# A macaron transformer block on one core: VectorE takes the low part of K one addition sooner in three rounds of its twelve

## The chip, the cores and the metric

The kernel runs on one core of one Trainium2 chip. The metric is the device time of one execution in microseconds (us), and lower is better. Times of the trace are microseconds from the first instruction of one profiled execution.

## The reference, cut to what matters

```python
x = x + 0.5 * ffn(layernorm(x), w_up, w_down)        # ternary weights, gelu
x = x + attention(layernorm(x), Wq, Wk, Wv, Wo)
x = x + 0.5 * ffn(layernorm(x), w_up, w_down)

# attention: 2048 tokens of width 128, 16 heads of 64
q, k, v = x @ Wq.T, x @ Wk.T, x @ Wv.T
sim = 50 * tanh((q @ k.T) / 8 / 50)
sim = where(causal, sim, finfo.min)
out = (softmax(sim) @ v) @ Wo.T
```

Everything is float32. The attention between the two feed-forward parts takes nearly all of the time.

## The kernel before, in words

The 16 heads are handled as 8 pairs. The 2048 queries are cut into 4 chunks of 512, and the keys into 16 tiles of 128. A **unit** is one tile of keys against one chunk of queries for both heads of a pair. Under the causal mask a pair has 36 units: 0 to 14 belong to chunk 3, 15 to 25 to chunk 2, 26 to 32 to chunk 1, and 33 to 35 to chunk 0. The first three of each chunk touch the diagonal and are masked. Three units make a **round**, so a pair has 12 rounds. Rounds 5 to 16 (the last five belong to the next pair) are the body of a hardware loop that runs 7 times; what comes before it and after it is written out. Rounds 12 to 16 therefore have the orders 0 to 4.

In a round the engines do this, each in its own written order, tied together by semaphores:

- TensorE (PE) forms the scores of the next round's three units (L522), then a side job, then the products of probabilities with V for this round's units ("attend", L544), then perhaps a second side job.
- ScalarE (ACT) applies tanh to the scores (L755, tile `clamped`) and the exponential (L776, tile `probs`). Between the tanh instructions it copies a new K or Q out of PSUM, rounded to the high part (L698).
- GpSimd (POOL) multiplies the diagonal units by the mask (L881), and adds the probabilities of two units of a pair, 8 and 20, to the running sum `psums` (L888).
- VectorE (DVE) adds the probabilities of the other units to `psums` (L1122; a copy, L1120, for the first unit of a chunk), and takes the results of the side jobs out of PSUM.

A **side job** is a small matmul job for this pair or the next: "K", "Q" and "V" project a chunk, "den" sums a chunk's denominators over the partitions (L500), "out" multiplies with Wo (L505), and "WT" and "WoT" turn weights. `JOBS` gives each a place: 2g stands behind the scores of round g, and 2g+1 behind its attends. All of them use one PSUM bank, so TensorE waits ahead of each side job until VectorE has taken the one before it:

```python
pe.wait_ge(side_taken, base + i)                                  # job(), L436
```

Taking a K or a Q means computing its low part, bank minus high part, once ScalarE has copied the high part (L1037, L1038). Both write under the one line L1038; the trace calls the tile of K `K`.

VectorE's order in a round is a word of `VECTOR_ORDER`. A digit is the addition of that unit of the round, A is the taking of the job of place 2g, and B that of the job of place 2g+1. The additions form a chain by the semaphore `summed`, in the order of the units. The places concerned here are 12 (K of chunk 3) and 13 ("out" of chunk 3) in round 6, 16 (K of chunk 2) and 17 (V of chunk 2) in round 8, and 24 (K of chunk 0) and 25 ("out" of chunk 1) in round 12. They are called K 3, out 3, K 2, V 2, K 0 and out 1 below.

Of the kernel before, what the change touches and what calls it, by code (L numbers as in the profile page):

```python
# [33 lines left out]
def bass_macaron_block(nc: bass.Bass, x, wq, wk, wv, wo, w_up, w_down, out):  # L34
# [31 lines left out]


    VECTOR_ORDER = ["01A2B"] * GROUPS
    VECTOR_ORDER[0] = "0A1B2"
    VECTOR_ORDER[5] = "0AB12"  # L70
    VECTOR_ORDER[9] = "0A1B2"
    VECTOR_ORDER[11] = "0AB12"

# [1181 lines left out]
```

## Time and profile before

| | us |
|---|---|
| median of 3 runs | 714.68 (714.62 to 714.83) |
| the profiled execution's own time | 715.3 |
| its span, first to last instruction | 713.6 |
| TensorE busy in the span | 690.7 |
| ScalarE busy | 600.0 |
| VectorE busy | 579.2 |
| GpSimd busy | 172.8 |

The profiled execution took 0.6 us longer than the median of the runs, and 1.7 us of it lie outside of its span. The mean granted TensorE clock was 0.993 of full speed. An engine's busy time leaves out its waits on semaphores; TensorE's counts matmuls with modelled ends.

### The profile page before, as it was taken

Reading aid. Unit: us, or ns where it says so; the run is one execution under the profiler, and the core shown is the slowest. Engines: PE = TensorE matmul, PEld = TensorE weight load, DVE = VectorE, ACT = ScalarE, POOL = GpSimd, SP = SyncE. Lnnn points to the kernel's source line nnn. Section 1 sums busy time; section 2 is a strip of 40 time slices with the busy share of each in tenths; the row PEclk is TensorE's granted clock in tenths of the full one; section 3 lists DMA queues with packets and bytes.
Section 4 is the critical chain, followed back from the end, with each engine's and each line's share of the span. In section 5 each row is a group of like instructions: output and inputs, shape, how many; then the busy total and the mean of one; then the engine's idle time right before and its main releaser. Section 6 shows DMA issues by size and latency. Waiting matters only on the chain. (4 is left out here: it accounts for less than half of the span.)

```text
span 713.6 us, 13990 instructions
## 1 busy us (share of the span) xinstructions
PE 690.7 (97%) x4786; PEld 378.5 (53%) x4786; DVE 579.2 (81%) x882; ACT 600.0 (84%) x524; POOL 172.8 (24%) x143
## 2 busy tenths in 40 slices
PE   8988999999999999999999999999999999999997
PEld 7864445454554455454545455445545454544577
DVE  6977787988789678978798878967897879889885
ACT  5775888889888998889888988899888998899752
POOL 2322131411212211313141121221131314115221
PEclk9999999999999999999999999999999999999989
DMA  3000000000000000000000000000000000000001
GB/s 104 12 2 0 1 16 2 1 2 15 0 0 0 4 11 0 0 4 11 0 0 0 15 0 0 0 4 11 0 0 4 0 0 0 0 1 0 1 9 52
DMA packets 9526, 5.01 MB, mean 7 GB/s; under 512 B 672, under 2 KB 9376, under 8 KB 9504
## 3 DMA queue, kind: packets, MB, share of 16 engines
q1 hardware_dynamic: 8832, 4.20, 2.1%
q10 hardware_dynamic: 672, 0.52, 0.2%
q8 instruction: 13, 0.21, 0.1%
q14 instruction: 9, 0.07, 0.0%
HBM read 3.67 MB, written 1.05 MB: 7 GB/s over the span
## 5 line engine op out<-in xcount | busy, mean ns | idle before, releaser
L1122 DVE TENSOR_TENSOR psums<-psums,probs 128x1024 f32<-128x1024 f32 (+3 forms) x268 | 294.7, 1100 | 30.5 <-ACT probs L776 21.4
L755 ACT ACTIVATE clamped<-psum 128x2048 f32<-128x2048 f32 (+2 forms) x200 | 262.6, 1337 | 59.8 <-PE psum L522 56.4
L776 ACT ACTIVATE probs<-clamped 128x3072 f32<-128x3072 f32 (+3 forms) x136 | 256.0, 1917 | 11.0 <-ACT clamped L755 8.7
L544 PE MATMUL psum<-probs,V 128*64 128x512 f32 (+3 forms) x1280 | 251.7, 529 | 4.1 <-DVE V L1061 2.5
L522 PE MATMUL psum<-Qs,K 64*128 64x512 f32 (+3 forms) x1920 | 221.2, 373 | 0.0
L522 PEld LDWEIGHTS psum<-Qs,K 64*128 64x128 f32 x1920 | 161.7, 185 | 65.9 <-issue 35.4
L881 POOL TENSOR_TENSOR probs<-probs,causal 128x256 f32<-128x256 f32 (+1 forms) x96 | 104.7, 1116 | 300.9 <-ACT probs L776 300.9
L544 PEld LDWEIGHTS psum<-probs,V 128*64 128x64 f32 x1280 | 89.1, 137 | 157.4 <-issue 146.2
L888 POOL TENSOR_TENSOR psums<-psums,probs 128x1024 f32<-128x1024 f32 x16 | 38.2, 2385 | 166.2 <-DVE psums L1122 166.2
L441 PE MATMUL psum<-xaT,WT 128*64 128x512 f32 x256 | 68.7, 616 | 0.9 <-DVE xaT L1066 0.9
L1120 DVE COPY psums<-probs 128x1024 f32<-128x1024 f32 x31 | 38.9, 1254 | 11.3 <-POOL probs L881 11.1
L1105 DVE TENSOR_TENSOR yT<-psum,yT 128x512 f32<-128x512 f32 x32 | 22.1, 689 | 25.7 <-PE psum L505 25.7
L447 PEld LDWEIGHTS psum<-WT,xaT 128*64 128x64 f32 x512 | 30.0, 140 | 20.7 <-issue 13.5
L505 PE MATMUL psum<-OT,WoT 128*64 128x512 f32 x128 | 33.8, 605 | 5.4 <-DVE K L1038 5.1
L447 PE MATMUL psum<-WT,xaT 128*64 128x128 f32 x512 | 34.7, 278 | 1.0
L1061 DVE COPY V<-psum 128x512 f32<-128x512 f32 x32 | 22.1, 689 | 14.8 <-PE psum L447 14.8
L419 PE MATMUL psum<-w_dn_t,probs 128*128 128x128 f32 x256 | 32.6, 284 | 0.3 <-DVE w_dn_t L996 0.3
L500 PE MATMUL psum<-psums,ones 128*64 128x512 f32 x120 | 32.4, 618 | 0.0
L419 PEld LDWEIGHTS psum<-w_dn_t,probs 128*128 128x128 f32 x256 | 31.2, 199 | 1.9 <-issue 1.0
L661 ACT ACTIVATE probs<-psum 128x512 f32<-128x512 f32 x32 | 16.9, 604 | 16.4 <-PE psum L396 16.4
L1088 DVE STREAM_TRANSPOSE den_t<-psum 128x512 f32<-128x512 f32 x32 | 22.8, 712 | 8.3 <-PE psum L500 8.3
L1038 DVE TENSOR_TENSOR Qs<-psum,Qs 128x512 fp32r<-128x512 f32 x32 | 22.0, 689 | 6.5 <-ACT Qs L698 6.4
(111 smaller groups left out, 432.7 us busy)
## 6 DMA issues: line engine op xcount, KB each, us to landing
X<-in_L_attn_x_dram SPq DMA_DIRECT2D x4, 256.0 KB, 5.2
out_dram<-X SPq DMA_DIRECT2D x4, 256.0 KB, 2.3
raw_qkv<-in_L_attn_Wq_dram SPq DMA_DIRECT2D x8, 64.0 KB, 1.8
raw_qkv<-in_L_attn_Wk_dram SPq DMA_DIRECT2D x8, 64.0 KB, 1.9
raw_qkv<-in_L_attn_Wv_dram SPq DMA_DIRECT2D x8, 64.0 KB, 1.9
raw_o<-in_L_attn_Wo_dram SPq DMA_DIRECT2D x8, 64.0 KB, 1.9
w_up_nat<-in_L_ffn_w_up_dram ACTq DMA_DIRECT2D x1, 256.0 KB, 3.9
w_dn_nat<-in_L_ffn_w_down_dram ACTq DMA_DIRECT2D x1, 256.0 KB, 4.7
```

What stands on the lines that cost most here:

```text
L419: last = pe.matmul(Y(k, r)[:, P * t:P * (t + 1)], h[:, r % 2, f, P * t:P * (t + 1)], w_dn_t[:, f, :], start=(f == 0), stop=(f == FT - 1))
L441: last = pe.matmul(bank[half, :], WT[:, "QKV".index(kind), half], xaT[:, cols], start=True, stop=True)
L447: last = pe.matmul(bank[half, P * t:P * (t + 1)], tokens[:, half], WT[:, "QKV".index(kind), :], start=True, stop=True)
L505: last = pe.matmul(bank[half, :], WoT[:, half], OT[:, rank[c] % 2, :], start=True, stop=True)
L522: last = pe.matmul(S(u % G)[:, a, col:col + width], K1[rows, kp, P * jt:P * (jt + 1)], Qs[rows, qp, CH * c + q:CH * c + q + width], start= ...
L544: last = pe.matmul(o, V[:, jt, DH * a:DH * (a + 1)], probs[:, u % PBUF, a, col:col + width], start=first, stop=last_one)
L755: act.activation(clamped[:, u % CBUF:u % CBUF + n, :, off:CH], banks[:, :, :, off:CH], ACT.Tanh, scale=SCALE / SOFTCLAMP).then_inc(clamp_d ...
L776: act.activation(probs[:, u % PBUF:u % PBUF + n, :, off:CH], clamped[:, u % CBUF:u % CBUF + n, :, off:CH], ACT.Exp, scale=SOFTCLAMP).then_ ...
L881: pool.tensor_tensor(tile, tile, keep, ALU.mult).then_inc(masked, 1)
L888: pool.tensor_tensor(total, total, probs[:, u % PBUF, :, :], ALU.add).then_inc(summed, 1)
L1120: dve.tensor_copy(total, new).then_inc(summed, 1)
L1122: dve.tensor_tensor(total, total, new, ALU.add).then_inc(summed, 1)
```

## The change

Three words of VectorE's order are changed. The new word of order 0 moves the taking of K 0 ahead of the first addition of round 12, and those of orders 6 and 8 move the taking of K 3 and of K 2 ahead of the second addition of their rounds. The words of the written-out rounds before the loop are given elsewhere, and `LAST_ORDER`, copied from `VECTOR_ORDER` and used for rounds 5 to 11 after the loop, sets its own words 6 and 8 and does not use word 0. So the change acts in the loop alone, three times in each of its 7 passes. No instruction is added or taken away, and no other engine's order is altered.

```diff
     VECTOR_ORDER = ["01A2B"] * GROUPS
-    VECTOR_ORDER[0] = "0A1B2"
+    VECTOR_ORDER[0] = "A01B2"
     VECTOR_ORDER[5] = "0AB12"
+    VECTOR_ORDER[6] = VECTOR_ORDER[8] = "0A12B"
     VECTOR_ORDER[9] = "0A1B2"
     VECTOR_ORDER[11] = "0AB12"
```

In the changed kernel every line behind the diff has a number higher by one. VectorE in round 6, before (L1122 adds units 18 and 19; unit 20 is GpSimd's; L1105 takes out 3):

```order
L1122 TENSOR_TENSOR psums<-psums,probs 128x1024 [waits summed]
L1114 REGISTER_ALU
L1116 REGISTER_ALU [waits exp_done]
L1122 TENSOR_TENSOR psums<-psums,probs 128x1024 [waits summed]
L1049 REGISTER_ALU
L1052 REGISTER_ALU [waits side_done]
L1037 REGISTER_ALU [waits scored]
L1038 TENSOR_TENSOR K<-psum,K 128x512 [waits high_copied]
L1049 REGISTER_ALU
L1105 TENSOR_TENSOR yT<-psum,yT 128x512 [waits side_done]
```

VectorE in round 6, changed:

```order
L1123 TENSOR_TENSOR psums<-psums,probs 128x1024 [waits summed]
L1050 REGISTER_ALU
L1053 REGISTER_ALU [waits side_done]
L1038 REGISTER_ALU [waits scored]
L1039 TENSOR_TENSOR K<-psum,K 128x512 [waits high_copied]
L1115 REGISTER_ALU
L1117 REGISTER_ALU [waits exp_done]
L1123 TENSOR_TENSOR psums<-psums,probs 128x1024 [waits summed]
L1050 REGISTER_ALU
L1106 TENSOR_TENSOR yT<-psum,yT 128x512 [waits side_done]
```

The low part of K 3 with its three waits now stands between the additions of units 18 and 19; the addition of unit 19, after which GpSimd may add unit 20, stands behind it.

VectorE in round 8, before (L1122 adds unit 25, L1120 copies unit 26, the first of chunk 1, L1061 takes V 2):

```order
L1122 TENSOR_TENSOR psums<-psums,probs 128x1024 [waits summed]
L1049 REGISTER_ALU
L1052 REGISTER_ALU [waits side_done]
L1037 REGISTER_ALU [waits scored]
L1038 TENSOR_TENSOR K<-psum,K 128x512 [waits high_copied]
L1112 REGISTER_ALU
L1116 REGISTER_ALU [waits masked]
L1120 COPY psums<-probs 128x1024 [waits summed]
L1049 REGISTER_ALU
L1061 COPY V<-psum 128x512 [waits pv_done,side_done]
```

VectorE in round 8, changed:

```order
L1053 REGISTER_ALU [waits side_done]
L1038 REGISTER_ALU [waits scored]
L1039 TENSOR_TENSOR K<-psum,K 128x512 [waits high_copied]
L1115 REGISTER_ALU
L1117 REGISTER_ALU [waits exp_done]
L1123 TENSOR_TENSOR psums<-psums,probs 128x1024 [waits summed]
L1113 REGISTER_ALU
L1117 REGISTER_ALU [waits masked]
L1121 COPY psums<-probs 128x1024 [waits summed]
L1050 REGISTER_ALU
L1062 COPY V<-psum 128x512 [waits pv_done,side_done]
```

The addition of unit 25 now stands behind the low part of K 2, directly ahead of the copy of unit 26, whose place ahead of V 2 is the same.

VectorE in round 12, before (L1120 copies the next pair's unit 0, the two L1122 of 768 and 256 elements add its unit 1, L1105 takes out 1):

```order
L1120 COPY psums<-probs 128x1024 [waits summed]
L1049 REGISTER_ALU
L1052 REGISTER_ALU [waits side_done]
L1037 REGISTER_ALU [waits scored]
L1038 TENSOR_TENSOR K<-psum,K 128x512 [waits high_copied]
L1112 REGISTER_ALU
L1116 REGISTER_ALU [waits masked]
L1122 TENSOR_TENSOR psums<-psums,probs 128x2x384 [waits summed]
L1116 REGISTER_ALU
L1122 TENSOR_TENSOR psums<-psums,probs 128x2x128 [waits summed]
L1049 REGISTER_ALU
L1105 TENSOR_TENSOR yT<-psum,yT 128x512 [waits side_done]
```

VectorE in round 12, changed:

```order
L1053 REGISTER_ALU [waits side_done]
L1038 REGISTER_ALU [waits scored]
L1039 TENSOR_TENSOR K<-psum,K 128x512 [waits high_copied]
L1113 ISA
L1117 REGISTER_ALU [waits masked]
L1121 COPY psums<-probs 128x1024 [waits summed]
L1113 REGISTER_ALU
L1117 REGISTER_ALU [waits masked]
L1123 TENSOR_TENSOR psums<-psums,probs 128x2x384 [waits summed]
L1117 REGISTER_ALU
L1123 TENSOR_TENSOR psums<-psums,probs 128x2x128 [waits summed]
L1050 REGISTER_ALU
```

The low part of K 0 now comes ahead of the copy of unit 0; both still precede the taking of out 1.

## Rows read from the trace of the kernel before

**Rows 1.** The page: the span, and busy time of each engine with its share.

```profile
span 713.6 us, 13990 instructions
PE 690.7 (97%) x4786; PEld 378.5 (53%) x4786; DVE 579.2 (81%) x882; ACT 600.0 (84%) x524; POOL 172.8 (24%) x143
```

**Rows 2.** Waits of the whole span: us in total, times, longest us.

```profile
PEld psum L447 <- DVE K L1038: 7.2, 7, 1.0
PE psum L505 <- DVE K L1038: 5.1, 14, 0.5
```

**Rows 3.** Timeline of PE in one pass of the loop: start, us, instructions, idle before.

```profile
268.18 1.89 PE L544 MATMUL psum<-probs,V 128*64 128x512 f32 x8
270.21 1.09 PE L447 MATMUL psum<-WT,xaT 128*64 128x128 f32 x16
...
273.52 1.08 PE L500 MATMUL psum<-psums,ones 128*64 128x512 f32 x4
...
281.44 2.75 PE L544 MATMUL psum<-probs,V 128*64 128x512 f32 x12
284.01 1.03 PE L505 MATMUL psum<-OT,WoT 128*64 128x512 f32 x4
...
287.99 2.32 PE L544 MATMUL psum<-probs,V 128*64 128x512 f32 x16
290.24 2.37 PE L522 MATMUL psum<-Qs,K 64*128 64x512 f32 x18
...
293.45 2.44 PE L544 MATMUL psum<-probs,V 128*64 128x512 f32 x16
296.38 1.08 PE L505 MATMUL psum<-OT,WoT 128*64 128x512 f32 x4 [0.49 <-DVE K L1038]
...
306.37 1.08 PE L441 MATMUL psum<-xaT,WT 128*64 128x512 f32 x4
...
331.72 2.74 PE L544 MATMUL psum<-probs,V 128*64 128x512 f32 x12
334.70 1.08 PE L505 MATMUL psum<-OT,WoT 128*64 128x512 f32 x4 [0.24 <-DVE K L1038]
```

**Rows 4.** Timeline of DVE in the same pass.

```profile
269.47 0.68 DVE L1038 TENSOR_TENSOR K<-psum,K 128x512 fp32r<-128x512 f32 x1
270.07 0.68 DVE L1120 COPY psums<-probs 128x1024 f32<-128x1024 f32 x1
...
285.97 1.68 DVE L1120 COPY psums<-probs 128x1024 f32<-128x1024 f32 x1 [0.19 <-POOL probs L881]
...
294.62 1.11 DVE L1120 COPY psums<-probs 128x1024 f32<-128x1024 f32 x1
295.65 0.68 DVE L1038 TENSOR_TENSOR K<-psum,K 128x512 fp32r<-128x512 f32 x1
...
305.27 0.68 DVE L1061 COPY V<-psum 128x512 f32<-128x512 f32 x1
...
332.82 1.23 DVE L1122 TENSOR_TENSOR psums<-psums,probs 128x1024 f32<-128x1024 f32 x1
333.97 0.68 DVE L1038 TENSOR_TENSOR K<-psum,K 128x512 fp32r<-128x512 f32 x1
```

**Rows 5.** Timeline of ACT in the same pass: the copies of K's high part.

```profile
268.40 0.59 ACT L698 CAST K<-psum 128x512 fp32r<-128x512 f32 x1 [0.45 <-PE psum L441]
...
293.78 0.58 ACT L698 CAST K<-psum 128x512 fp32r<-128x512 f32 x1
...
332.14 0.58 ACT L698 CAST K<-psum 128x512 fp32r<-128x512 f32 x1
```

**Rows 6.** Timeline of POOL in the same pass: masks.

```profile
270.94 1.31 POOL L881 TENSOR_TENSOR probs<-probs,causal 128x512 f32<-128x512 f32 x1 [3.72 <-ACT probs L776]
...
285.81 1.29 POOL L881 TENSOR_TENSOR probs<-probs,causal 128x512 f32<-128x512 f32 x1
...
294.00 1.18 POOL L881 TENSOR_TENSOR probs<-probs,causal 128x256 f32<-128x256 f32 x1
```

## The prediction

> **What bounds the kernel now.** I read the page first: TensorE is busy for 690.7 of the span's 713.6 us, ScalarE for 600.0 and VectorE for 579.2 [rows 1]. So the end is set by TensorE, and what can be won is the time in which TensorE stands still. Next the waits: ahead of L505, the "out" job, TensorE stood idle 14 times, 5.1 us in all, until VectorE had finished the low part of K; the weight loads of L447, the V job, were held up by the same line 7 times [rows 2]. The loop has 7 passes, so 14 is two places in each pass and 7 is one. Then the timeline of one pass, for the three places: out 3 starts at 334.70 behind an idle time of 0.24, out 1 at 296.38 behind 0.49, and V 2 at 270.21, where the attends' modelled end was 268.18 + 1.89 = 270.07 [rows 3]. VectorE's low parts of K 3, K 0 and K 2 end at 334.65, 296.33 and 270.15 [rows 4], each 0.05 or 0.06 ahead of TensorE's start. These are the three low parts that the change moves.
>
> **What each stop costs.** Modelled ends overlap the next start, so I measure from start to start against places without a stop. Three full attends (12 matmuls) and the job behind them: 284.01 - 281.44 = 2.57. In round 6 the same takes 334.70 - 331.72 = 2.98: lost 0.41. In round 8 there are two attends (8 matmuls): two thirds of 2.57 are 1.71, and it takes 270.21 - 268.18 = 2.03: lost 0.32. In round 12 there are 16 matmuls, of diagonal units. The like group takes 290.24 - 287.99 = 2.25 with a busy time of 2.32; here the busy time is 2.44, so 0.12 is a stop inside of the attends, which the change does not touch. It takes 296.38 - 293.45 = 2.93, less 2.37: lost 0.56. [Rows 3] carry all of this. Sum 1.29 per pass, 9.0 us in 7 passes. The other bound of this price is what shows as idle or as a gap: 0.24 + 0.14 + 0.49 = 0.87 per pass, 6.1 us. I take 1.29, since the start-to-start times of the undisturbed jobs are measured in the same pass.
>
> **When the low parts end afterwards.** An addition starts 333.97 - 332.82 = 1.15 ahead of a low part behind it, and a low part 270.07 - 269.47 = 0.60 ahead of what follows it [rows 4].
> - Round 6: the low part can take the place of the addition of unit 19, at 332.82; ScalarE's copy of the high part ended at 332.14 + 0.58 = 332.72 [rows 5]. It ends at 333.50. TensorE, without a stop, is ready for out 3 at 331.72 + 2.57 = 334.29. The wait is gone with 0.7 to spare. Behind it the addition of unit 19 ends 0.60 later, and with it GpSimd's of unit 20; that falls where VectorE waits for TensorE's out 3 anyway.
> - Round 8: VectorE is free at 269.47 - 1.15 = 268.32 or a little before, but ScalarE's copy ends at 268.40 + 0.59 = 268.99 [rows 5]. That was hidden and comes out now: VectorE idles 0.7. The low part runs from 269.02 to 269.70, and V 2 may start at 269.76. TensorE is ready at 268.18 + 1.71 = 269.89. The wait is gone, by 0.13 only. ScalarE's copy itself waited for TensorE's K job, so these times move together when TensorE comes sooner.
> - Round 12: the low part takes the copy's place at 294.62; ScalarE was done at 293.78 + 0.58 = 294.36 [rows 5]. It ends at 295.30, and TensorE is ready at 293.45 + 2.37 = 295.82. The wait is gone with 0.47 to spare.
>
> **What the moved work meets.** In round 12 the copy of unit 0 took 1.11, where the copy of unit 26 took 0.68 [rows 4]; a mask ran on GpSimd until 294.00 + 1.18 = 295.18 [rows 6], and 295.18 + 0.6 is the end of the slow copy. Moved behind the low part it starts at 295.22, when the mask is over, so I give it 0.68. The addition of unit 1, which started 0.60 behind the low part at 296.25, then starts at 295.22 + 0.68 + 0.03 = 295.93, 0.32 sooner. This matters once: the Q 2 job at 306.37 needs V 0 taken, which ended at 305.27 + 0.68 = 305.95 with no idle time on VectorE ahead of it [rows 3, 4]. TensorE, 0.56 sooner, arrives at 305.81. With the copy as slow as before it would wait 0.19; with VectorE 0.32 sooner it does not wait.
> The Trainium skill (SBUF — State Buffer, Who interferes with whom) has a rule for this: a GpSimd instruction that reads SBUF and a VectorE instruction that is a two-port copy or has two SBUF inputs exclude each other, while one with at most one SBUF input goes on. By it the low part (bank in PSUM, high part in SBUF) fills the time in which the copy was shut out. The rows agree, 1.11 against 0.68. Without the rule the sum would be less by 7 times 0.19, 1.3 us.
>
> **The sum.** Profiled execution 715.3 - 9.0 = 706.3, span 704.6. The median lies 0.6 below the profiled time, which gives 705.7. I say **705.8**, as the starts are read to 0.01 and a pass may lose that much at each place.
>
> **The rivals.**
> 1. The gain of round 8 is given back by the copy of unit 26. The addition of unit 25, moved behind the low part, starts at 269.62 and takes 1.23; the copy starts at 270.88. GpSimd's mask of unit 27 starts at 270.94 [rows 6], 0.06 later. Had the mask gone first: the copy of unit 33 started at 285.97 and took 1.68 [rows 4] beside a mask that ran until 285.81 + 1.29 = 287.10 [rows 6], so it stood until the mask had ended. Likewise the copy of unit 26 would end at 272.25 + 0.6 = 272.85, V 2 would be taken at 273.5, and the job of den 2, which TensorE reaches at 273.52 - 0.32 = 273.20 [rows 3], would wait 0.3. Then 0.97 per pass remain: 6.8 us, 707.9. For it: the two starts are nearly equal. Against it: both hang on the same end of ScalarE's copy, so the order should be the same in every pass. By the same page's rule whoever starts first keeps the other out, which leaves the 0.3 with GpSimd, where nobody is waiting.
> 2. Only a part is won, since TensorE coming sooner meets VectorE: the 0.19 at Q 2 above, or a like one at the out 2 job, or the 0.13 margin at V 2 failing. Between 0.87 and 1.1 per pass: 6.1 to 7.7 us, 707 to 708.6.
> 3. No change: the moved waits come back behind another engine, so that a pass stays as long. ScalarE would have to be it, the busiest after TensorE. Against it: 600.0 us of work in a span of 704.6 leave it 15% idle, and the row of K 2's high part shows it waiting 0.45 for TensorE [rows 1, 5]. 714.7, or 713 if a small part stays.
> 4. Slower: both masks of round 9 get ahead of the copy of unit 26. With 1.31 for the first and 1.18 (the slow one of [rows 6]) for the second the copy starts at 273.43, ends at 274.11, V 2 is taken at 274.8, and den 2 starts 1.33 later than the 273.52 of now [rows 3]. Against that stand 0.97 from the other two places, so a pass is longer by 0.36, 2.5 us in all, 717.2. It decides when V 2 is taken later than 274.4, 0.9 beyond rival 1. Nothing in the rows shows a VectorE instruction passed over twice.
> That the change does nothing is excluded for the order itself; only the waits can survive it.
>
> **How the numbers follow.** My forecast 0.58, rival 1 0.17, rival 2 0.14, rival 3 0.06, rival 4 0.05. The likeliest case gives 705.8, with 704.9 to 706.6 as its own range (a tenth of a us per pass either way). The range reaches to rivals 1 and 2: 704.8 to 708.6. A measurement of this kernel can tell about 0.2%, 1.4 us, from no change. Faster by more: the first three cases and a little of the third rival, 0.90; within: 0.05; slower: 0.05.
>
> **What would show it.** In the profile after, TensorE's idle time ahead of L506 until the low part of K should be gone (14 times to none), and that of the weight loads of L448 too; VectorE should show a new idle time of 0.7 ahead of the low part of K 2, until ScalarE's copy, 7 times. A pass should be 1.29 shorter, the copy of unit 0 should take 0.68 and no wait should stand ahead of Q 2 (L442). Rival 1 shows as a wait of TensorE ahead of L501 for the taking of V (L1062) and a copy of unit 26 of over 1 us; rival 4 as the same, more than 1 us long. The forecast is wrong if the low part of K 2 ends later than TensorE's attends, if GpSimd's masks run first, or if the start-to-start times without a stop hold an overlap that these places do not have.

## The result and the profile after

| | before | after |
|---|---|---|
| median, us | 714.65 (713.97 to 714.87, 6 runs) | 704.0 (703.33 to 707.13, 6 runs) |
| ratio | | 0.986, 95% interval 0.984 to 0.9881 |
| profiled execution's own time / span | 715.3 / 713.6 | 703.33 / 701.6 |
| mean granted TensorE clock | 0.993 | 0.998 |

The changed kernel is 10.65 us faster. The direction was forecast; the size was not: 704.0 lies 0.8 below the range of 704.8 to 708.6.

The page of the changed kernel, span and busy time, to set against [rows 1]:

```profile
span 701.6 us, 13990 instructions
PE 683.3 (97%) x4786; PEld 378.2 (54%) x4786; DVE 574.6 (82%) x882; ACT 599.2 (85%) x524; POOL 176.3 (25%) x143
```

Its waits over the whole span (us in total, times, longest), against [rows 2]:

```profile
DVE psums L1123 <- POOL psums L889: 8.6, 8, 1.4
PE psum L545 <- DVE V L1062: 4.0, 2, 2.5
PEld psum L448 <- DVE K L1039: 4.0, 7, 0.6
```

The 14 stops ahead of the "out" job are gone from the list: its idle time is now 0.3 us in the whole span, 0.2 of it one wait in the part behind the loop. VectorE has a new wait for GpSimd's addition in every pass, which the delayed addition of unit 19 brings. Nobody stands behind it. TensorE's 4.0 is two stops ahead of the loop.

The timeline of TensorE in one pass of the changed kernel, at the places of [rows 3]:

```profile
265.11 1.89 PE L545 MATMUL psum<-probs,V 128*64 128x512 f32 x8
266.83 1.04 PE L448 MATMUL psum<-WT,xaT 128*64 128x128 f32 x16
267.80 2.35 PE L523 MATMUL psum<-Qs,K 64*128 64x512 f32 x18
...
290.01 2.44 PE L545 MATMUL psum<-probs,V 128*64 128x512 f32 x16
292.29 1.03 PE L506 MATMUL psum<-OT,WoT 128*64 128x512 f32 x4
293.24 2.33 PE L523 MATMUL psum<-Qs,K 64*128 64x512 f32 x18
...
302.23 1.08 PE L442 MATMUL psum<-xaT,WT 128*64 128x512 f32 x4
...
327.58 2.74 PE L545 MATMUL psum<-probs,V 128*64 128x512 f32 x12
330.15 1.03 PE L506 MATMUL psum<-OT,WoT 128*64 128x512 f32 x4
331.11 2.37 PE L523 MATMUL psum<-Qs,K 64*128 64x512 f32 x18
```

No row has an idle time. The jobs themselves are shorter too: out 1 and out 3 take 1.03 where [rows 3] have 1.08, and V 2 takes 1.04 for 1.09. The weight loads of these jobs show where that may come from. In the kernel before, those of out 1 start together with its matmuls, at 296.38. In the changed kernel they start at 292.07, 0.22 ahead of the matmuls, while the attends still run.

The scores behind the three jobs of the kernel before, which its earlier rows did not show (same view, the pass of [rows 3]):

```profile
271.24 2.35 PE L522 MATMUL psum<-Qs,K 64*128 64x512 f32 x18
...
297.39 2.33 PE L522 MATMUL psum<-Qs,K 64*128 64x512 f32 x18
...
335.71 2.34 PE L522 MATMUL psum<-Qs,K 64*128 64x512 f32 x18
```

From the attends' start to the start of these scores: round 6, 335.71 - 331.72 = 3.99 before and 3.53 after, 0.46 won. Round 8, 3.06 before and 2.69 after, 0.37. Round 12, 3.94 before and 3.23 after, 0.71. The sum is 1.54 per pass.

VectorE around the low part of K 2 and of K 0 after the change, against [rows 4], and GpSimd's mask of unit 27, against [rows 6]; one fence for each engine:

```profile
265.95 0.69 DVE L1039 TENSOR_TENSOR K<-psum,K 128x512 fp32r<-128x512 f32 x1 [0.73 <-ACT K L699]
266.56 1.22 DVE L1123 TENSOR_TENSOR psums<-psums,probs 128x1024 f32<-128x1024 f32 x1
267.80 0.69 DVE L1121 COPY psums<-probs 128x1024 f32<-128x1024 f32 x1
268.41 0.68 DVE L1062 COPY V<-psum 128x512 f32<-128x512 f32 x1
...
291.08 0.68 DVE L1039 TENSOR_TENSOR K<-psum,K 128x512 fp32r<-128x512 f32 x1
291.68 0.68 DVE L1121 COPY psums<-probs 128x1024 f32<-128x1024 f32 x1
```

```profile
267.86 1.79 POOL L882 TENSOR_TENSOR probs<-probs,causal 128x512 f32<-128x512 f32 x1 [3.73 <-ACT probs L777]
```

VectorE's new idle time of 0.73 is there. The copy of unit 26 starts at 267.80, 0.06 ahead of the mask, and the mask takes 1.79 instead of 1.31. The copy of unit 0 takes 0.68 instead of 1.11.

The length of a pass is best read over many: ScalarE's copy of K 1's high part in the second and in the last pass, five passes apart, first before, then after:

```profile
204.84 0.58 ACT L698 CAST K<-psum 128x512 fp32r<-128x512 f32 x1
...
591.41 0.58 ACT L698 CAST K<-psum 128x512 fp32r<-128x512 f32 x1
```

```profile
202.96 0.58 ACT L699 CAST K<-psum 128x512 fp32r<-128x512 f32 x1
...
581.79 0.58 ACT L699 CAST K<-psum 128x512 fp32r<-128x512 f32 x1
```

(591.41 - 204.84) / 5 = 77.31 and (581.79 - 202.96) / 5 = 75.77: a pass is 1.55 shorter, 7 of them 10.8 us. That is the 10.65 of the medians. The granted clock has no part in it: within the loop it was 1.00 in both traces. The rows give the stretch, its length, the busy time of PE, PEld, DVE, ACT and POOL (with instructions), the granted clock, the DMA share and GB/s, first before, then after:

```profile
105.00:646.00 541.00, 535.09 (x3732) 271.94 (x3729) 446.61 (x540) 484.10 (x378) 124.35 (x98) 1.00 0.01 3
```

```profile
105.00:635.40 530.40, 530.40 (x3733) 273.69 (x3729) 442.01 (x539) 483.25 (x379) 128.28 (x99) 1.00 0.01 3
```

The spans differ by 12.0. Outside of the loop the profiled execution of the kernel before took some 1.7 more behind it, where its clock was low for longer (last section), and some 0.4 less ahead of it.

### The profile page after: what moved, and what is told of

It reads as the page before. It is cut to its first block and busy times, and to the rows that moved or that the text cites. A ratio compares the mean times of both kernels' runs of the same rounds, so it can differ in the third digit from the quotient of the medians.

```text
span 701.6 us, 13990 instructions
## 1 busy us (share of the span) xinstructions
PE 683.3 (97%) x4786; PEld 378.2 (54%) x4786; DVE 574.6 (82%) x882; ACT 599.2 (85%) x524; POOL 176.3 (25%) x143
## 5 line engine op out<-in xcount | busy, mean ns | idle before, releaser
L882 POOL TENSOR_TENSOR probs<-probs,causal 128x256 f32<-128x256 f32 (+1 forms) x96 | 108.2, 1152 | 285.7 <-ACT probs L777 285.7
L1121 DVE COPY psums<-probs 128x1024 f32<-128x1024 f32 x31 | 36.0, 1161 | 11.3 <-POOL probs L882 11.1
L1039 DVE TENSOR_TENSOR K<-psum,K 128x512 fp32r<-128x512 f32 x32 | 22.0, 686 | 5.8 <-ACT K L699 5.7
```

What stands on the lines that cost most here:

```text
L882: pool.tensor_tensor(tile, tile, keep, ALU.mult).then_inc(masked, 1)
L1121: dve.tensor_copy(total, new).then_inc(summed, 1)
```

## The experiments

All were compared with the kernel before on the same chip. The first four shared its runs (714.42, 711.99 to 718.22), the next three too (714.87, 712.17 to 715.48), and the last two (714.83, 712.15 to 715.72). "Pass" is read as above, over five passes. The diffs are cut to what matters, and stand against the changed kernel unless the text says otherwise.

| run | median, us (lowest to highest) | ratio to before, 95% interval | pass, us |
|---|---|---|---|
| round 12 only | 710.98 (707.22 to 711.5) | 0.9942, 0.9916 to 0.9968 | 76.59 |
| round 6 only | 710.95 (708.76 to 712.08) | 0.9947, 0.9932 to 0.9963 | 76.85 |
| round 8 only | 712.01 (709.88 to 712.54) | 0.9971, 0.9958 to 0.9983 | 76.93 |
| changed, copy of unit 26 late | 706.95 (706.49 to 707.46) | 0.9901, 0.9878 to 0.9924 | 76.26 |
| changed, round 6 sooner still | 707.5 (707.07 to 711.22) | 0.9916, 0.9894 to 0.9938 | 76.30 |
| changed, V 1 sooner | 704.42 (701.42 to 705.44) | 0.9857, 0.9833 to 0.9881 | |
| changed, V 1 and V 2 sooner | 701.33 (701.03 to 704.61) | 0.9824, 0.9804 to 0.9844 | |
| changed, again | 703.53 (703.09 to 707.16) | 0.9856, 0.9833 to 0.9879 | 75.77 |
| changed, V 1, V 2 and Q 2 sooner | 702.93 (700.16 to 707.16) | 0.9833, 0.9799 to 0.9867 | |

**One place alone, three times.** Theory A says that a stop costs more than the prediction counted, since the job behind it runs slower; theory B that the prediction's prices hold singly, and that the rest comes of the three together.

```diff
-    VECTOR_ORDER[6] = VECTOR_ORDER[8] = "0A12B"
```

> Only the word of order 0 is changed (the low part of K 0 in round 12). Theory A: a stop costs TensorE the time from the attends' start to the start of the scores behind the job, so the slower job behind a stop (1.08 us against 1.03) counts too: 0.71 per pass, a pass of 76.57 us, 5.0 us in all, 709.7. Theory B: each stop costs what the prediction gave it, 0.56 here, a pass of 76.72, 3.9 us in all, 710.7, and the rest of the gain comes only when all three are moved.

```diff
-    VECTOR_ORDER[0] = "A01B2"
-    VECTOR_ORDER[6] = VECTOR_ORDER[8] = "0A12B"
+    VECTOR_ORDER[0] = "0A1B2"
+    VECTOR_ORDER[6] = "0A12B"
```

> Only the word of order 6 is changed (the low part of K 3 in round 6). Theory A: 0.46 per pass, a pass of 76.82 us, 3.2 us in all, 711.4. Theory B: 0.41 per pass, a pass of 76.87, 2.9 us in all, 711.8. The pass in the trace has to tell them apart, not the time.

```diff
-    VECTOR_ORDER[0] = "A01B2"
-    VECTOR_ORDER[6] = VECTOR_ORDER[8] = "0A12B"
+    VECTOR_ORDER[0] = "0A1B2"
+    VECTOR_ORDER[8] = "0A12B"
```

> Only the word of order 8 is changed (the low part of K 2 in round 8). Theory A: 0.37 per pass, a pass of 76.91 us, 2.6 us in all, 712.0. Theory B: 0.32 per pass, a pass of 76.96, 2.2 us in all, 712.4. In both the copy of unit 26 still starts 0.06 ahead of the mask of unit 27; if the mask goes first here, the gain is near nothing.

ScalarE's copy of K 1's high part in the second and the last pass, in this order:

```profile
204.31 0.58 ACT L698 CAST K<-psum 128x512 fp32r<-128x512 f32 x1
...
587.24 0.57 ACT L698 CAST K<-psum 128x512 fp32r<-128x512 f32 x1
```

```profile
206.00 0.58 ACT L699 CAST K<-psum 128x512 fp32r<-128x512 f32 x1
...
590.24 0.58 ACT L699 CAST K<-psum 128x512 fp32r<-128x512 f32 x1
```

```profile
204.54 0.58 ACT L699 CAST K<-psum 128x512 fp32r<-128x512 f32 x1
...
589.20 0.58 ACT L699 CAST K<-psum 128x512 fp32r<-128x512 f32 x1
```

The passes are 0.73, 0.46 and 0.38 shorter than 77.31. Theory A had 0.71, 0.46 and 0.37, theory B 0.56, 0.41 and 0.32. The three add up to 1.57, and together they give 1.55: nothing comes of the combination, and theory B is out. The lengths that were expected start from a pass of 77.28 before, so in rounds 6 and 8 the measured lengths lie between the two theories; there it is the difference to 77.31 that decides. The times say less. The round 12 kernel had runs at 707.2 and at 711, and its median missed 709.7 by 1.3, though its pass is within 0.02.

**The copy of unit 26 behind the mask.** This makes rival 1 of the prediction happen, by moving the copy across the 0.06. The run also declares the tile `spare` and lets VectorE wait once, ahead of the loop, for the constants.

```diff
+                    if u == first_unit[1]:
+                        for i in range(3):
+                            dve.tensor_copy(spare[:, i, :], ones[:, 0:4])
                     if u == first_unit[c]:
                         dve.tensor_copy(total, new).then_inc(summed, 1)
```

> The changed kernel with three copies of 4 elements put on VectorE ahead of the copy of unit 26, so that this copy comes about 0.2 us later, behind the start of GpSimd's mask of unit 27, which it now precedes by 0.06. Rival 1 of the prediction: then the mask goes first, the copy stands until it has ended and ends near 0.6 behind it, V 2 is taken 1.3 later than in the changed kernel, and the job of den 2 waits 0.3 to 0.5: 2 to 3.5 us more than the changed kernel, 706 to 707.5. Other theory: a copy and a mask that overlap only slow each other a little, V 2 is taken about 0.25 later, den 2 has 1.0 to spare, and the time stays at 704.0.

VectorE, GpSimd and TensorE there:

```profile
268.66 1.42 DVE L1123 COPY spare<-ones 128x4 f32<-128x4 f32 x3
270.00 0.68 DVE L1125 COPY psums<-probs 128x1024 f32<-128x1024 f32 x1
270.60 0.68 DVE L1063 COPY V<-psum 128x512 f32<-128x512 f32 x1
```

```profile
268.72 1.34 POOL L883 TENSOR_TENSOR probs<-probs,causal 128x512 f32<-128x512 f32 x1 [3.73 <-ACT probs L778]
```

```profile
271.41 1.08 PE L502 MATMUL psum<-psums,ones 128*64 128x512 f32 x4 [0.40 <-DVE V L1063]
```

The mask now runs undelayed, 1.34, and VectorE stands until it has ended. It stands in its small copies, and in one of the three only: over the whole trace one small copy takes 0.16 to 1.28, with a median of 0.17. The copy of unit 26 itself then runs at its own 0.68. V 2 is taken at 271.28, den 2 waits 0.40 for it, a pass is 0.49 longer, and the kernel takes 706.95, 2.95 more than the changed one, as expected. So the mechanism of rival 1 was right; its price, 0.32 per pass in the prediction, measured 0.49. The 0.06 by which the copy comes first is worth some 3 us.

**Round 6 sooner by one more addition.**

```diff
-    VECTOR_ORDER[6] = VECTOR_ORDER[8] = "0A12B"
+    VECTOR_ORDER[6], VECTOR_ORDER[8] = "A012B", "0A12B"
```

> The changed kernel, with the low part of K 3 moved sooner by one more addition (order 6 is A012B), ahead of the additions of units 18 and 19. Theory that one addition sooner is the right place: ScalarE's copy of the high part sets when the low part can run, at the time at which it runs in the changed kernel, so nothing is won ahead of out 3; the two additions, GpSimd's of unit 20 behind them, and those of units 21 and 22 all come 1.25 later, the low part of Q 3 ends about 0.45 behind the arrival of TensorE at V 3, and TensorE stops there for 0.5, or 0.55 with the slower job behind a stop: 3.5 to 3.9 us more than the changed kernel, 707.5 to 707.9. Rival: VectorE's idle time behind out 3 (0.79 and 1.03 us) takes up the delay, and the time stays at 704.0.

VectorE from the low part of K 3 to that of Q 3, and TensorE at V 3:

```profile
331.85 0.69 DVE L1039 TENSOR_TENSOR K<-psum,K 128x512 fp32r<-128x512 f32 x1 [1.23 <-ACT K L699]
332.46 2.47 DVE L1123 TENSOR_TENSOR psums<-psums,probs 128x1024 f32<-128x1024 f32 x2
334.85 0.68 DVE L1106 TENSOR_TENSOR yT<-psum,yT 128x512 f32<-128x512 f32 x1
337.44 2.49 DVE L1123 TENSOR_TENSOR psums<-psums,probs 128x1024 f32<-128x1024 f32 x2 [1.91 <-POOL psums L889]
339.85 0.69 DVE L1039 TENSOR_TENSOR Qs<-psum,Qs 128x512 fp32r<-128x512 f32 x1
```

```profile
340.58 1.09 PE L448 MATMUL psum<-WT,xaT 128*64 128x128 f32 x16 [0.29 <-DVE Qs L1039]
```

The low part stood 1.23 for ScalarE, the additions came later by that, VectorE waited 1.91 for GpSimd's addition of unit 20, and the low part of Q 3 ended at 340.54, where TensorE had come. A pass is 76.30, 0.53 longer; 707.5 as expected. One addition sooner is right here, and two give a third of the whole gain back.

**Ahead of the loop.** The changed kernel's trace shows two long stops of TensorE there, for V 2 (2.50) and V 1 (1.55).

```diff
-            round_of(0, 1, FIRST_JOBS, 0, 0, 0, "B012", first=True)
-            round_of(0, 2, FIRST_JOBS, 0, 0, 0, "A01B2", first=True)
+            round_of(0, 1, FIRST_JOBS, 0, 0, 0, "B01", first=True)
+            first_take("V", 1)
+            round_of(0, 1, FIRST_JOBS, 0, 0, 0, "2", first=True)
+            round_of(0, 2, FIRST_JOBS, 0, 0, 0, "01B2", first=True)
```

> The changed kernel, with one move in the part ahead of the loop: VectorE takes V of chunk 1 one addition sooner, ahead of that of unit 5, where TensorE stops for 1.55 us in the attends of round 2. Theory: V 1 is taken near 73.7 to 74.4 instead of 74.94 to 75.62, TensorE goes on 1.25 sooner, and no job behind it needs what VectorE does later: 702.8. Rival: the additions run late and ScalarE, GpSimd or the next V take the gain back: 703.5 to 704.0.

TensorE's attends at V 1 and its next stop:

```profile
74.04 1.94 PE L545 MATMUL psum<-probs,V 128*64 128x512 f32 x8 [0.22 <-DVE V L1062]
...
83.53 0.33 PE L456 MATMUL psum<-ident,raw_o 128*128 128x128 f32 x1 [0.83 <-DVE Qs L1039]
```

The stop shrank from 1.55 to 0.22, and one of 0.83 came ahead of the WoT job, which had none. That is a loss of the rival's kind, at a place that it did not name: the low part of Q. From the attends of V 2 to the copy of K 1 in the second pass the trace takes 138.11 us against 138.52 in the changed kernel (202.15 - 64.04 and 202.96 - 64.44), so 0.4 is left of the 1.25. The median, 704.42, missed the 702.8 of the theory and does not resolve the 0.4.

Then V 2 as well, taken between the update and the statistics of the last chunk (the diff stands against the run before; it leaves out the new argument of `update_first`, which is called between the two):

```diff
-            update_first(3)
-            first_take("V", 2)
+            update_first(3, lambda: first_take("V", 2))
```

> As the one before, and VectorE also takes V of chunk 2 ahead of the statistics of the last chunk, where TensorE stops for 2.50 us. Theory: that stop shrinks by 1.4, but the chain statistics, root, normalised xa 0 comes later by 0.5, so that 0.7 are left there; with V 1 together 1.9: 702.1. Rival: xa 0 comes as late as before, TensorE waits there instead, and the time is that of the kernel with V 1 alone.

TensorE's attends at V 2 and the job behind them, which transposes the normalised tokens of chunk 0 (xa 0):

```profile
66.49 2.80 PE L545 MATMUL psum<-probs,V 128*64 128x512 f32 x12 [0.89 <-DVE V L1064]
70.51 0.63 PE L460 MATMUL psum<-ident,xn 128*128 128x128 f32 x4 [1.22 <-DVE xn L959]
```

The stop reads 0.89 instead of 2.50, and 1.22 came ahead of xa 0. But the 0.89 does not show that the move works. The run with V 1 alone, in which V 2 was not moved, has 0.93 there, and the kernel before has 0.94:

```profile
64.04 2.79 PE L545 MATMUL psum<-probs,V 128*64 128x512 f32 x12 [0.93 <-DVE V L1062]
```

In these three traces the granted clock was low just ahead of the attends of V 2 (0.83 to 0.86 from 60 to 70 us), so TensorE came later and stopped for less. In the run with V 2 sooner VectorE even waited for TensorE's V 2 job:

```profile
65.65 0.69 DVE L1064 COPY V<-psum 128x512 f32<-128x512 f32 x1 [1.36 <-PE psum L448]
```

From the start of TensorE's last L469 job ahead of the stop, the attends of V 2 start after 66.49 - 59.71 = 6.78, and after 64.44 - 57.60 = 6.84 in the changed kernel; xa 0 starts 1.2 later than there (10.80 against 9.57). What moving V 2 is worth at full clock this trace cannot show, and the rival is not excluded. The median of 701.33 is 2.7 below the changed kernel's, but it was taken on another chip, and the intervals of the two ratios (to 0.9844, and from 0.984) just touch.

Last, the changed kernel once more, and the run with V 1 and V 2 sooner, now with Q 2 of round 3 one addition sooner as well (the diff stands against that run):

```diff
-            for g in range(3, ROT):
-                round_of(0, g, FIRST_JOBS, 0, 0, 0, "01A2B", first=True)
+            round_of(0, 3, FIRST_JOBS, 0, 0, 0, "0A12B", first=True)
+            round_of(0, 4, FIRST_JOBS, 0, 0, 0, "01A2B", first=True)
```

> The changed kernel again, to stand on the same chip as the two below: 704.0. Its loop should take 75.77 us per pass, and what differs between its runs should go with the granted clock.

> The changed kernel with V 1 and V 2 taken sooner ahead of the loop, and Q of chunk 2 one addition sooner in round 3, since taking V 1 sooner left a new stop of 0.83 us ahead of the WoT job, until the low part of Q. Theory: that stop goes, and with the slower job behind it 0.85: 0.9 below the kernel without it, 700.4 to 701.3, and 2.7 to 3.6 below the changed kernel. Rival: the low part of Q waits for ScalarE's copy or GpSimd's addition there, and the time is that of the kernel with V 1 and V 2 alone, 701.3 to 702.1.

The changed kernel came out as before, 703.53 with a pass of 75.77. In the other the stop of 0.83 is gone. Its median, 702.93, missed the expected 700.4 to 701.3. Its six runs were 700.16, 700.41 and 700.66 at a mean granted clock of 1.0, and 705.2, 705.5 and 707.16 at 0.993 to 0.99; the five of the changed kernel on the same chip lay between 703.09 and 707.16, none at 1.0. So the lowest fell by 2.9 and the medians by 0.6, and the two groups differ in their clock. At like clocks nothing shows: 705.2 to 707.16 stand against 705.96 at 0.993 and 707.13 and 707.16 at 0.99 in the changed kernel. An estimate for the full clock: the profiled run of the changed kernel (703.48) lost 1.6 us to the low clock behind the loop (last section), so it would take some 701.9 without, and the three runs at 1.0 lie 1.2 to 1.7 below that, about half of what was expected. A gain is likely and not shown: the clock moves a run by more.

## Why the prediction missed, point by point

- **That TensorE bounds the kernel, and that three low parts stop it**: right. The three stops went, and the passes shrank by what they had cost, one by one and together.
- **What each stop costs**: this step failed. The prediction measured from the attends' start to the job's start, 1.29 per pass. The job behind a stop is slower by 0.05 (1.08 against 1.03 for "out" in [rows 3], and 1.09 against 1.04 for V 2), and this was not counted: 0.05 in round 6, 0.06 in round 8, 0.06 in round 12. In round 12 the comparison was also with a place where scores follow the attends, not an "out" job; the job starts 290.01 + 2.44 - 292.29 = 0.16 ahead of their modelled end, not 0.07, which is the other 0.09. Together 1.29 became 1.55 over five passes, and 9.0 us became 10.8. The mechanism was right and the term was sized 0.26 per pass too small, 1.8 us in all, which is the whole distance from 705.8 to 704.0. The lower bound of 0.87 served the range on the one side, and on the other nothing opened it but a tenth per pass, 0.7 us (by that the likeliest case reaches to 705.1; the prediction has 704.9).
- **When the low parts end**: right. K 2's ends at 265.95 + 0.69 = 266.64 and V 2 starts at 266.83, the spare 0.13 beyond the 0.06 that a start needs behind VectorE's end.
- **What the moved work meets in round 12**: right. The copy of unit 0 takes 0.68, and Q 2 (302.23) has no wait. The Trainium skill's rule (SBUF — State Buffer, Who interferes with whom) held: the copy, 1.11 beside a mask, takes 0.68 behind it, and the low part takes 0.68 beside it.
- **Rival 1**: rightly held off. The copy came first in every pass, by the 0.06 that was worked out, and the run with the late copy shows the other side.
- **The signs named**: that the weight loads of the V job would no longer be held up by the low part of K was wrong. They still are, 7 times, 4.0 us instead of 7.2, since the load waits until K 2 is taken (266.64; it starts at 266.69); the matmuls of the attends hide it. The later addition of GpSimd costs VectorE 1.03 per pass and nobody else, as said.
- **The range's lower end** held no slack for the clock either, and the changed kernel's own runs lie up to 3.8 us apart.

## What to carry to other kernels

Where one engine is busy for 97%, count its stops and price each from the last undisturbed start ahead of it to the first undisturbed start behind the slowed instruction, against a place with the same neighbours. A waited-for instruction should be moved until the wait for it is gone, and no further. Here one addition sooner won 0.38 to 0.73 per place and pass, and a second one in round 6 cost 0.53. Whether it then stands waiting for its own input does not decide it: in round 8 VectorE idles 0.73 for ScalarE and the move still pays, in round 6 it idled 1.23 and did not. What decides is whether a later job on the busy engine needs what was pushed back. A stop that shrinks in a trace is no gain until the granted clock ahead of it is compared too. Where two engines' starts lie within 0.1 us of each other, work out which comes first and what the other order costs.

## What the runs showed of the hardware

- A VectorE copy from SBUF to SBUF and a GpSimd mask did not share: whichever started first ran at its own time, and the other took longer (the mask 1.79 instead of 1.31; in the run with the late copy one copy of 4 elements 1.28 instead of 0.17). A start 0.06 earlier decided it, and the same way in all seven passes.
- The spread between runs of one kernel, up to 4 us in the changed kernel and more in others, goes largely with the mean granted clock, but not with it alone: the kernel with only round 6 changed had runs of 708.76 and of 710.96, both at 0.998. Where the clock fell differs from run to run, in the eleven profiled executions always outside of the loop. Behind the loop the same kind of stretch reads (columns as above), first before, then after the change:

```profile
680.00:700.00 20.00, 18.61 (x113) 16.12 (x112) 13.60 (x49) 9.77 (x18) 5.81 (x4) 0.83 0.05 14
```

```profile
669.00:689.00 20.00, 18.62 (x120) 15.94 (x119) 15.15 (x56) 10.38 (x20) 5.81 (x4) 0.91 0.05 14
```

Within these stretches the granted clock was 0.50, the lower of its two levels (1.2 GHz), from 688 to 693 us before and from 679 to 681 after. Ahead of that it was 1.00, with TensorE busy for 10.0 of the ten us from 670 to 680 before, and for 8.62 of those from 668 to 678 after.

What a fall costs depends on where it falls. Behind the loop of the changed kernel, the work from the first matmul of L396 to the transposes of L464 took 684.61 - 677.53 = 7.08 us; in the run with V 1 and V 2 sooner, at full clock, it took 685.89 - 680.39 = 5.50. So 1.6 us were lost. Ahead of the loop of the kernel before (0.86 from 60 to 70 us) nothing was: TensorE came later to the stop for V 2, which was 0.94 instead of 2.50, and the attends started 64.04 - 57.19 = 6.85 behind the job ahead, as in the changed kernel at full clock (6.84).

In the run with V 1, V 2 and Q 2 sooner it was low ahead of the loop instead, and full behind it:

```profile
60.00:70.00 10.00, 8.70 (x54) 5.40 (x54) 6.58 (x24) 6.10 (x4) 3.05 (x2) 0.83 0.00 1
...
680.00:690.00 10.00, 9.93 (x78) 9.55 (x79) 7.95 (x32) 4.71 (x9) 4.05 (x3) 1.00 0.09 27
```

What sends the clock down in one run and not in the next stayed open.
